# Expert sum of a gated convolution block: last rows and edge rows as maxima on VectorE and GpSimd, relus on ScalarE

### What is the reference?

```python
out = zeros_like(x)
for e in range(4):
    g = gate(x, gk1[e], gk2[e])           # most of each image is masked to zero
    y = conv3x3(g, w1[e]) + b1[e]
    y = relu(bn(y, gamma1[e], beta1[e]))
    y = conv3x3(y, w2[e]) + b2[e]
    y = bn(y, gamma2[e], beta2[e])        # mean and variance over batch and image
    out = out + relu(y + x)
```

### Which lines change?

- The inner rows start at row 7, not 8. Six blocks of eight rows and one of four (rows 7 to 58) go through TensorE as before. The first two relus of the first block are VectorE's, and ScalarE does all others.
- The last inner rows (59 to 62) no longer pass through TensorE. VectorE uses relu(U + z) = max(U, -z) + z: for each expert one operation X = max(U, -z) + X on rows 59 to 62, then the sum of the -z is subtracted once.
- The edge rows are now rows 0 to 6 and row 63. VectorE forms scale * Z + U for all eight in one operation of 512 elements for each expert. Three experts' maxima and their sum are GpSimd's, the fourth's maximum is added to `X` by VectorE. ScalarE has no part in it.
- The averages are multiplied behind the first copies of `U`, and use other banks. `Z` is copied in two pieces per expert, with the last row first.
- There are nine statistics (one of 64 and one of 448 elements for the edge rows) where there were eight, in another order.

```diff
-RELU_ROWS = ((8, 16), (16, 24), (24, 32), (32, 40), (40, 48), (48, 56), (56, H - 1), (6, 8))
+RELU_ROWS = tuple((7 + CR * i, 7 + CR * (i + 1)) for i in range(6)) + ((55, 59),)
+HINGE_ROWS = (59, H - 1)
...
@@ gpsimd @@
+            step(gp.tensor_tensor(NZ[:, :, 0:4], Z[:, :, 7 * W:8 * W:21], by_column(Q2[:, 5, :]), ALU.mult))
+            step(gp.tensor_tensor(NZ[:, :, 0:4], by_column(offsets), NZ[:, :, 0:4], ALU.subtract))
...
-            gp.wait_ge(edge_rows_relu, 2)
-            gp.tensor_tensor(T2[2][:, 0:7 * W], T2[2][:, 0:7 * W], T2[3][:, 0:7 * W], ALU.add).then_inc(edge_sum_step, 1)
-            gp.wait_ge(edge_rows_relu, 4)
-            gp.tensor_tensor(T2[0][:, 0:7 * W], T2[0][:, 0:7 * W], T2[1][:, 0:7 * W], ALU.add).then_inc(edge_sum_step, 1)
-            gp.wait_ge(edge_sum_step, 2)
-            gp.tensor_tensor(T2[0][:, 0:7 * W], T2[0][:, 0:7 * W], T2[2][:, 0:7 * W], ALU.add).then_inc(edge_sum_step, 1)
...
+            half = OT[0]
+            gp.wait_ge(edge_rows_shifted, 1)
+            gp.tensor_scalar(half[:, :], T2[1][:, :], NZ[:, 1, 4:5], NZS[:, 0, 4:5], ALU.max, ALU.subtract).then_inc(edge_sum_step, 1)
+            for e in (2, 3):
+                gp.wait_ge(edge_rows_shifted, e)
+                gp.tensor_scalar(T2[e][:, :], T2[e][:, :], NZ[:, e, 4:5], None, ALU.max).then_inc(edge_sum_step, 1)
+                gp.wait_ge(edge_sum_step, 2 * e - 2)
+                gp.tensor_tensor(half[:, :], half[:, :], T2[e][:, :], ALU.add).then_inc(edge_sum_step, 1)
+                gp.wait_ge(edge_sum_step, 2 * e - 1)
+            gp.wait_ge(edge_rows_half, 2)
+            gp.tensor_tensor(X[:, 0:7 * W], X[:, 0:7 * W], half[:, W:CH], ALU.add).then_inc(edge_rows_added, 1)
+            gp.tensor_tensor(X[:, (H - 1) * W:PIX], X[:, (H - 1) * W:PIX], half[:, 0:W], ALU.add).then_inc(edge_rows_added, 1)
...
@@ scalar @@
-                for b in range(1, B):
+                for b in range(2 if i == 0 else 0, B):
                     act.wait_ge(experts_copied, B * i + b + 1)
                     act.activation(RE[i % 2][:, b, 0:m], copy_bank(i, b)[:, 0:m], ACT.Relu, bias=ZE[:, 0:1]).then_inc(relu_by_scalar, 1)
-                if 1 <= i < 1 + NE:
-                    e = Z_ORDER[i - 1]
-                    act.wait_ge(edge_rows_step, i)
-                    act.activation(T2[e][:, 0:7 * W], T2[e][:, 0:7 * W], ACT.Relu, bias=Q2[:, 6, e:e + 1]).then_inc(edge_rows_relu, 1)
...
@@ vector @@
+            def shift_edge_rows(e):
+
+                ve.scalar_tensor_tensor(T2[e][:, :], Z[:, e, :], Q2[:, 5, e:e + 1], UB[:, 0:CH], ALU.mult, ALU.add).then_inc(edge_rows_shifted, 1)
...
+            for e in (1, 2, 3):
+                shift_edge_rows(e)
+            add_rows(0)
+            shift_edge_rows(0)
+            ve.wait_ge(offsets_ready, 1)
+            ve.wait_ge(edge_rows_shifted, NE)
+            for at, src in ((slice(0, 7 * W), slice(W, CH)), (slice((H - 1) * W, PIX), slice(0, W))):
+                ve.scalar_tensor_tensor(X[:, at], T2[0][:, src], NZ[:, 0, 4:5], X[:, at], ALU.max, ALU.add).then_inc(edge_rows_half, 1)
+            add_rows(1)
+            ve.wait_ge(offsets_ready, 2)
+            h0, h1 = HINGE_ROWS
+            hinge = lambda m: m[:, h0 * W:h1 * W].rearrange("p (r c) -> p r c", c=W)[:, :, 1:W - 1]
+            for e in range(NE):
+                step(ve.scalar_tensor_tensor(hinge(X), hinge(U), NZ[:, e, 1:2], hinge(X), ALU.max, ALU.add))
+            add_rows(2)
+            step(ve.tensor_scalar(hinge(X), hinge(X), NZS[:, 0, 1:2], None, ALU.subtract))
+            ve.wait_ge(edge_cols_added, 1)
+            stats3(0)
+            stats3(1)
+            add_rows(3)
+            stats3(2)
+            add_rows(4)
+            stats3(3)
+            add_rows(5)
+            stats3(4)
+            stats3(5)
             ve.wait_ge(edge_rows_added, 2)
-            stats3(N_RELU - 1)
+            ve.bn_stats(ST[:, 7, :], X[:, 0:7 * W])
+            ve.bn_stats(ST[:, 8, :], X[:, (H - 1) * W:PIX])
+            add_rows(6)
             ve.wait_ge(x3_rows_done, N_RELU)
-            ins = stats3(0)
+            ins = ve.bn_stats(ST[:, 6, :], X[:, 55 * W:h1 * W])
             step(ins)
-            coefs(4)
+            coefs(4, NCH + 1)
```

More of the change, by code:

```diff
@@ L85 @@
 EDGE_ROWS = ((1, 11), (11, 56), (56, SROWS))
-RELU_ROWS = ((8, 16), (16, 24), (24, 32), (32, 40), (40, 48), (48, 56), (56, H - 1), (6, 8))
+RELU_ROWS = tuple((7 + CR * i, 7 + CR * (i + 1)) for i in range(6)) + ((55, 59),)
 N_RELU = len(RELU_ROWS)
-Z_ORDER = (2, 3, 0, 1)
-COPY_BANKS = (4, 5, 6, 7, 0, 1) * 6
+HINGE_ROWS = (59, H - 1)
+COPY_BANKS = (4, 5, 6, 0, 7, 1) * 5
 PB, CB, B1, G1, BE1, B2, G2, BE2 = 0, 1, 2, 3, 4, 5, 9, 13
@@ L200, in build @@
         QO = sb("QO", [P, 2])[0]
-        ZC = sb("ZC", [P, NE, 2])[0]
+        NZ = sb("NZ", [P, NE, 5])[0]
+        NZS = sb("NZS", [P, 2, 5])[0]
         QV = sb("QV", [P, 1 + NE])[0]
@@ L205, in build @@
         N4 = sb("N4", [P, 3, NE])[0]
-        EC = sb("EC", [P, NE, H - 7, 2])[0]
+        EC = sb("EC", [P, NE, H - 8, 2])[0]
         S1 = sb("S1", [P, 5, 6])[0]
@@ L294, in build @@
         hidden_by_scalar = sem("hidden_by_scalar")
-        edge_rows_step = sem("edge_rows_step")
-        edge_rows_relu = sem("edge_rows_relu")
+        edge_rows_shifted = sem("edge_rows_shifted")
+        edge_rows_half = sem("edge_rows_half")
+        scale_ready = sem("scale_ready")
+        offsets_ready = sem("offsets_ready")
         edge_sum_step = sem("edge_sum_step")
@@ L705, in _ @@
             gp.wait_ge(bn_power_done, 3)
-            step(gp.tensor_tensor(Q2[:, 5, :], RSQ[:, 1:1 + NE], PAR[:, G2:G2 + NE], ALU.mult))
+            gp.tensor_tensor(Q2[:, 5, :], RSQ[:, 1:1 + NE], PAR[:, G2:G2 + NE], ALU.mult).then_inc(scale_ready, 1)
+            gp.wait_ge(scale_ready, 1)
             gp.wait_ge(mean_ready, 1)
-            step(gp.tensor_tensor(Q2[:, 6, :], N4[:, 2, :], Q2[:, 5, :], ALU.mult))
-            gp.tensor_tensor(Q2[:, 6, :], Q2[:, 6, :], PAR[:, BE2:BE2 + NE], ALU.add).then_inc(bn2_ready, 1)
@@ L710, in _ @@
[L710 to L717, removed]
+            by_column = lambda m: m.rearrange("p (e a) -> p e a", a=1).broadcast_to([P, NE, 4])
@@ new lines, in _ @@
+            offsets = NZ[:, :, 4]
+            step(gp.tensor_tensor(offsets, N4[:, 2, :], Q2[:, 5, :], ALU.mult))
+            gp.tensor_tensor(offsets, offsets, PAR[:, BE2:BE2 + NE], ALU.subtract).then_inc(offsets_ready, 1)
+            gp.wait_ge(offsets_ready, 1)
+            gp.wait_ge(raw_z_copied, 2 * NE)
+            step(gp.tensor_tensor(NZ[:, :, 0:4], Z[:, :, 7 * W:8 * W:21], by_column(Q2[:, 5, :]), ALU.mult))
+            step(gp.tensor_tensor(NZ[:, :, 0:4], by_column(offsets), NZ[:, :, 0:4], ALU.subtract))
@@ new lines, in _ @@
+            edge = lambda m: m[:, 7 * W:(H - 1) * W].rearrange("p (r c) -> p r c", c=W)[:, :, 0:W:W - 1]
+            gp.wait_ge(norm2_done, 2)
+            gp.tensor_tensor(EC[:, :, :, :], edge(U).rearrange("p (a r) c -> p a r c", a=1).broadcast_to([P, NE, H - 8, 2]),
+                             NZ[:, :, 0:4:3].rearrange("p e (a c) -> p e a c", a=1).broadcast_to([P, NE, H - 8, 2]), ALU.subtract).then_inc(edge_cols_step, 1)
+            step(gp.tensor_tensor(NZS[:, :, :], NZ[:, 0:2, :], NZ[:, 2:4, :], ALU.add))
@@ L718, in _ @@
+            gp.tensor_tensor(NZS[:, 0, :], NZS[:, 0, :], NZS[:, 1, :], ALU.add).then_inc(offsets_ready, 1)
             gp.wait_ge(edge_cols_step, 1)
@@ L725, in _ @@
             gp.tensor_tensor(edge(X), edge(X), EC[:, 0, :, :], ALU.add).then_inc(edge_cols_added, 1)
-            gp.wait_ge(edge_rows_relu, 2)
-            gp.tensor_tensor(T2[2][:, 0:7 * W], T2[2][:, 0:7 * W], T2[3][:, 0:7 * W], ALU.add).then_inc(edge_sum_step, 1)
-            gp.wait_ge(edge_rows_relu, 4)
-            gp.tensor_tensor(T2[0][:, 0:7 * W], T2[0][:, 0:7 * W], T2[1][:, 0:7 * W], ALU.add).then_inc(edge_sum_step, 1)
-            gp.wait_ge(edge_sum_step, 2)
-            gp.tensor_tensor(T2[0][:, 0:7 * W], T2[0][:, 0:7 * W], T2[2][:, 0:7 * W], ALU.add).then_inc(edge_sum_step, 1)
-            gp.wait_ge(edge_sum_step, 3)
-            gp.tensor_tensor(X[:, 0:6 * W], X[:, 0:6 * W], T2[0][:, 0:6 * W], ALU.add).then_inc(edge_rows_added, 1)
-            gp.tensor_tensor(X[:, (H - 1) * W:PIX], X[:, (H - 1) * W:PIX], T2[0][:, 6 * W:7 * W], ALU.add).then_inc(edge_rows_added, 1)
+            half = OT[0]
[10 more added lines that the diff above has]
+            gp.tensor_tensor(X[:, (H - 1) * W:PIX], X[:, (H - 1) * W:PIX], half[:, 0:W], ALU.add).then_inc(edge_rows_added, 1)
             rstd(4)
@@ L812, in _ @@
             act.activation(U[:, :], X[:, :], ACT.Identity, bias=NMR[:, 0:1], scale=RS[:, 0:1]).then_inc(norm2_done, 1)
+            act.activation(UB[:, 0:W], X[:, PIX - W:PIX], ACT.Identity, bias=NMR[:, 0:1], scale=RS[:, 0:1]).then_inc(norm2_done, 1)
             act.wait_ge(w3_summed, 1)
@@ L830, in _ @@
                     act.wait_ge(two_counted, 1)
```

(82 more changed lines are left out.)

### What did one profiled run look like?

The page is one execution under the profiler, slowest core; times in us unless marked ns, Lnnn a source line. Parts: engine busy times, 40 slices in busy tenths (PEclk is TensorE's granted clock), DMA queues, the critical chain, the costliest instruction groups (busy, mean ns, idle before and its releaser), DMA issues.

```text
span 360.1 us, 13103 instructions
## 1 busy us (share of the span) xinstructions
PE 343.1 (95%) x5868; PEld 280.8 (78%) x5868; DVE 245.0 (68%) x375; ACT 96.0 (27%) x213; POOL 131.2 (36%) x277
## 2 busy tenths in 40 slices
PE   4999999999999999999999999799999999799993
PEld 3668999999999999999999999533376632467672
DVE  4684878888879789888888798833434269902262
ACT  1462002504225025034231050100051269432200
POOL 3538766849888250060151000318001065200001
PEclk9999999999999999999999999999999999999999
DMA  7913000000201203003013733242000000031023
GB/s 239 232 36 97 6 3 2 3 4 24 68 2 33 61 2 75 18 12 80 2 40 85 163 71 82 67 106 66 2 2 0 4 4 0 2 85 42 4 90 149
DMA packets 11688, 18.55 MB, mean 51 GB/s; under 512 B 3760, under 2 KB 4272, under 8 KB 11504
## 3 DMA queue, kind: packets, MB, share of 16 engines
q1 hardware_dynamic: 11056, 16.66, 18.3%
q10 hardware_dynamic: 576, 1.05, 0.8%
HBM read 6.13 MB, written 2.10 MB: 23 GB/s over the span
## 4 chain that ended last, share of the span: by engine, by line
PE 86%; DVE 8%; DMA 2%; issue 1%; POOL 1%; ACT 0%; POOLq 0%; SPq 0%; DVEq 0%; ACTq 0%
PE ps L894 55%; PE ps L1001 8%; PE ps L1101 5%; PE ps L1126 5%; PE ps L1042 3%; PE ps L1072 2%; DMA X<-in_x 2%; PE ps L948 2%; PE ps L1085 1%; PE ps L1032 1%; PE ps L966 1%; DVE UB L1155 1%; DVE ST L1389 1%; DVE PROD L1189 1%; PE ps L960 1%
## 5 line engine op out<-in xcount | busy, mean ns | idle before, releaser
L894 PE MATMUL ps<-WHI,HI 32*128 32x512 f32 x1152 | 147.6, 386 | 0.5 <-DVE PQ L1159 0.5
L894 PE MATMUL ps<-WHI,LO 32*128 32x512 f32 x1152 | 147.5, 386 | 0.0
L894 PE MATMUL ps<-WLO,HI 32*128 32x512 f32 x1152 | 146.8, 385 | 0.0
L894 PEld LDWEIGHTS ps<-WHI,HI 32*128 32x128 f32 x1152 | 131.4, 183 | 1.2 <-DVE PQ L1159 0.6
L894 PEld LDWEIGHTS ps<-WHI,LO 32*128 32x128 f32 x1152 | 130.9, 183 | 1.5 <-issue 1.0
L894 PEld LDWEIGHTS ps<-WLO,HI 32*128 32x128 f32 x1152 | 131.3, 183 | 0.6
L1189 DVE TENSOR_TENSOR PROD<-ps,PT 128x512 f32<-128x512 f32 x128 | 85.2, 684 | 28.1 <-PE ps L894 28.1
L1197 DVE TENSOR_REDUCE RED<-PROD 128x64 f32<-128x1024 f32 x64 | 78.1, 1220 | 2.2
L548 POOL TENSOR_TENSOR LO<-UB,HI 128x630 fp32r<-128x630 f32 (+1 forms) x24 | 34.8, 1481 | 62.8 <-ACT HI L752 54.7
L788 ACT ACTIVATE SUMS<-TURN 32x128 f32<-32x128 f32 x112 | 34.5, 308 | 52.9 <-DVE TURN L1205 51.7
L752 ACT ACTIVATE HI<-UB 128x630 fp32r<-128x630 f32 (+1 forms) x24 | 15.8, 722 | 92.5 <-PE ps L894 83.9
(11 more groups left out here) (258 smaller groups left out, 314.8 us busy)
## 6 DMA issues: line engine op xcount, KB each, us to landing
SK<-X SPq DMA_DIRECT2D x104, 64.0 KB, 2.0
RA<-in_w SPq DMA_DIRECT2D x12, 192.0 KB, 5.3
out_x<-OT SPq DMA_DIRECT2D x8, 256.0 KB, 2.2
SK<-X SPq DMA_DIRECT2D x4, 384.0 KB, 5.2
YQ<-IMG SPq DMA_DIRECT2D x16, 66.0 KB, 2.3
X<-in_x ACTq DMA_DIRECT2D x4, 256.0 KB, 5.9
X<-in_x SPq DMA_DIRECT2D x4, 256.0 KB, 5.5
W2A<-in_w2a SPq DMA_DIRECT2D x4, 144.0 KB, 2.5
```

Of the source, the lines that this page charges most:

```text
L894: ins = pe.matmul(product_bank(n), strip_pixels(m, b, g, tap), wt[32 * b:32 * b + 32, tap, :], start=(i == 0), stop=(i == PROD_TAPS - 1))
```

### How fast was the old version?

| what | before |
|---|---|
| time, median of 3 | 362.4 us (362.31 to 362.76) |
| profiled execution, its time | 361.93 us |
| profiled execution, its span | 360.1 us |
| TensorE busy | 343.1 us (95%) |
| VectorE busy | 245.0 us (68%) |
| GpSimd busy | 131.2 us (36%) |
| ScalarE busy | 96.0 us (27%) |
| granted TensorE clock, mean | 0.998 of full speed |

### What was expected?

The last VectorE statistic was taken to bound the kernel: GpSimd's edge rows, pushed by collisions from 307.7 to near 312, end it near 313.7, about 2 us later than 311.57, giving 364.2 us, between 360.9 and 365.9; slower 0.60.

### Faster or slower?

New time over old: 1.0102, so slower.

| what | before | after |
|---|---|---|
| time, median | 362.36 us (361.72 to 362.76, 4 runs) | 365.91 us (365.2 to 366.82, 4 runs) |
| ratio, 95% interval | | 1.0102 (1.0083 to 1.0122) |
| profiled execution: time, span | 361.93, 360.1 us | 366.82, 364.9 us |
| granted TensorE clock, mean | 0.998 | 0.972 |
| TensorE, VectorE busy | 343.1, 245.0 us | 347.7, 243.8 us |

The kernel became slower by 3.55 us. GpSimd is busy for 6.7 us longer, VectorE and ScalarE for about as long as before. TensorE is busy for 4.6 us longer with 30 matmuls fewer, and its mean granted clock is lower: 0.972 against 0.998.

The account below looks back on a forecast made before the run.

Parts of the forecast that it names:

- The time moves with the end of the last statistic: Between the second averages and fourth normalization: nothing after VectorE's three closing row statistics, done at 311.57 us before, can start earlier.
- ScalarE no longer binds, done near 305.6: ScalarE's inner relus, 22 full and four half, take about 14.8 us from 290.8, so it stops limiting the stage.
- GpSimd ends near 312 because the engines shut each other out: GpSimd's edge rows end near 312 instead of 307.7, as VectorE's new two-SBUF-input operations, about 5.8 us, collide with its chain.
- the three maxima, taken at 1.45 us each: GpSimd's added edge-row maxima of 512 elements, sized from 456 elements taking 1.38 us; part of its estimated 16 us.
- The last statistics end near 313.7: VectorE's closing statistics, if most of the collision is paid on both sides, end about 2 us later than before.
- the 1.9 us of VectorE work behind GpSimd: VectorE work following GpSimd's edge rows; without collisions it takes the end from 307.7 to 309.6 us.
- Unhindered, the change would gain 2 us: Without VectorE and GpSimd collisions, the last statistic ends at 309.6 us and the kernel takes 360.4; faster had chance 0.30.

### Why was the prediction wrong?

The forecast was slower, 364.2 us with up to 365.9 allowed, because VectorE and GpSimd would shut each other out. The kernel took 365.91 us, 3.55 more than before, twice what was forecast. The direction held; the main cause was another, and it was not in the prediction at all.

**Main cause: the fillers, TensorE operations that compute nothing and keep it busy.** (Times in the trace count from the start of the span.) The change put the last addition to `X` behind four statistics, and the last nine fillers wait for that addition. They started at 313.08 us instead of 309.83, with TensorE idle from 311.16 on; the granted clock fell to 0.50, they took 5.84 us instead of 4.36, and the convolution, which before started 3.07 us behind the last statistic and so could have started near 313.75 + 3.07 = 316.8, started at 318.85 us. With that wait alone taken away the ratio to the kernel before fell from 1.0102 to 1.0053, to 363.47 us: about half of the loss.

**The other half lies ahead of the last statistic, and there too TensorE's clock held the end, with GpSimd right behind it.** The change also took fillers out around the averages. The granted clock fell to 0.50 from 290 to 300 us, so ScalarE got its copies late and ended at 310.46 us; GpSimd's edge rows ended at 310.29. With GpSimd's edge rows alone cut to 8 elements the last statistic ended as late as before that cut, 27.78 us after the second masked convolution, and the kernel took 365.26 us. Putting most of the fillers around the averages back, alone, let ScalarE end 2.3 us sooner after that convolution and left 365.45 us, because VectorE then waited 1.82 us for GpSimd and the last fillers still ran late. GpSimd ended 1.25 us later there than in the changed kernel: these fillers delayed the averages that it needs by 0.8 us, and more of its operations fell beside VectorE's. With the fillers mended at both places the kernel took 363.19 us, and with GpSimd's edge rows cut as well 361.87, that of the kernel before. So of this half the fillers, as they were put, gave back 0.3 us (363.47 to 363.19), and the remaining 1.3 us went only when GpSimd's work was cut too. That a lack of fillers suffices is shown from the other side: the kernel before, with its own taken out around the averages, took 365.0 us (ratio 1.0073).

Point by point:

- *"The time moves with the end of the last statistic."* This step failed. That end was forecast near 313.7 us and came at 313.75, but the convolution started 5.10 us behind it, where it was 3.07 before. Those 2.03 us are the fillers, and I had not asked what they wait for: the prediction had no term for them.
- *"ScalarE no longer binds, done near 305.6."* Failed. Its work was sized well (13.3 + 1.6 = 14.9 us against 14.8), but it idled 4.2 us waiting for TensorE's copies (1.4 us with the fillers put back), ended at 310.46, and stood in the chain that ended last.
- *"GpSimd ends near 312 because the engines shut each other out."* A collision exists, but this term was too large. GpSimd ended at 310.29. Against undisturbed operations of nearly the same size it lost 0.34 + 0.38 us (two operations of 16 elements), 0.30 (one of 112), 0.23 (a maximum) and 0.14 (an addition), together 1.39 us, and at most 0.5 us more in the column operation of 448 elements, so under 2 us where the forecast had 4.3. Its own work was larger than forecast: the three maxima, taken at 1.45 us each, took 2.07, 1.79 and 1.56, and the first, which also subtracts, took 2.08 in another kernel where no VectorE operation with two SBUF inputs ran beside it. That both sides pay was not in the rows either: the addition beside the lengthened shift of the kernel before took 1.13 us, no longer than the two that followed (1.14). In the changed kernel VectorE paid little: its first three shifts took 2.06 us, 0.69 each.
- *"The last statistics end near 313.7."* Met in number by luck: the end came from ScalarE's relus behind a slow TensorE, at the moment at which GpSimd was done too. The prediction's own terms, 312 and the 1.9 us of VectorE work behind GpSimd, add up to 313.9 and so to some 364.7 us, a little more than the 364.2 that it states.
- *"Unhindered, the change would gain 2 us."* With the fillers mended and most of GpSimd's edge rows left out, the stage was 0.6 us shorter than before and the median the same (ratio 0.9995, 0.9974 to 1.0015). The gain was mis-sized too, even under these terms.

What stays open: how much of GpSimd's share is the added work and how much the collisions was not separated by a run; no kernel kept the clock up around the averages without delaying them; and no kernel cut GpSimd with only the last wait gone.

### What carries over to other kernels?

When a change moves an operation to another place, look for everything that waits for it, also for what computes nothing: fillers behind a wait that has moved are a delay, not a help. Fillers in a tuned kernel belong to the stage's timing; take them out or shift them only after asking what TensorE does in that stretch without them, and read the granted clock stretch by stretch. Fillers ahead of work that others wait for delay it: ask who reads what stands behind them. When lifting one limit brings nothing, look which engine is waited for then, and lift the two together before dropping either.

### What did the runs show of the hardware?

- The granted clock fell to 0.50 at 290 us although TensorE showed as busy for 1.74 and 1.86 us of the two stretches of 2.00 us ahead of it, in which it ran copies, one filler and the averages. With three more fillers there, and two behind the averages, it stayed at 1.00 in that kernel's profiled execution. The same edit did not hold it in another kernel's (0.65 and 0.50 from 294 to 298 us).
- A maximum with one value per partition on GpSimd, 512 elements, took 1.56 us with no VectorE operation with two SBUF inputs beside it, one that also subtracts a value per partition 2.08, and an addition of two tensors 1.27.
- The same GpSimd addition of 10 elements took 0.21 us while VectorE was idle, and 0.67 in the kernel with fillers put back, where a VectorE shift with two SBUF inputs ran beside it; that shift took 1.16 us instead of 0.74. The Trainium skill ("GPSIMD Engine Reference", section "1. Specifications") says that GpSimd shares its SBUF interfaces with VectorE and contends with VectorE instructions that have two SBUF inputs. The trace agrees, with these four times.
